# Conditioning a row between the two halves of the up products in a fused AdaLN feed-forward kernel

### What does this kernel compute?

```python
q_emb = relu(cond @ W3 + b3)                       # 128 x 256
z = (n * x + sum over tokens of x) * q_emb         # n = 32
h = relu(z @ W2c + b2)
xq = quant(h)                                      # by the row's largest value, 127 steps
x1, x3 = split(xq @ w13.T, 2)                      # 704 columns each
gated = relu(x1)**2 * x3
iq = quant(rmsnorm(gated) * norm_w)
out = x + iq @ w2.T
```

### What was edited?

In PE's program the condition of tile s + 3 is issued between part 0 and part 1 of the up products of tile s, for every step from tile 1 on. Before, it stood behind both parts. In step 0 and in the steps ahead of it the order stays as it was. No instruction is added or taken away.

```diff
@@ -449,10 +449,12 @@
                         up(s, part, 1, ps).then_inc(ready, 1)
                         if s.first_is(0) and part == 0:
                             condition(cond.ahead(-1))
+                        elif part == 0 and cond.live:
+                            condition(cond)
                 filling = s.live and s.before(DOWN_BEHIND)
                 if filling:
                     turn_hidden(s.ahead(TURN_AHEAD))
-                if cond.live and not s.first_is(-1):
+                if cond.live and (s.first_is(0) or s.before(-1)):
                     condition(cond)
                 if s.ahead(TURN_AHEAD).live and not filling:
                     turn_hidden(s.ahead(TURN_AHEAD))
```

### Where does the old version spend its time?

One profiled execution on the slowest core, in us unless ns is written; L12 is line 12 of the kernel. 1 busy time (PEld: TensorE's weight loads), 2 busy tenths in 40 slices (PEclk: granted clock), 3 DMA queues, 4 the chain that ended last, 5 costly groups with the idle time before them and its releaser, 6 DMA issues.

```text
span 193.0 us, 4196 instructions
## 1 busy us (share of the span) xinstructions
PE 177.1 (92%) x1134; PEld 159.6 (83%) x1134; DVE 162.3 (84%) x421; ACT 132.5 (69%) x236; POOL 104.4 (54%) x237
## 2 busy tenths in 40 slices
PE   7548987699999999999999999999999999999963
PEld 4228965599999998899889999899889999999862
DVE  1046579999999999999999999999999999998881
ACT  3255674777677767778877767776778887787831
POOL 1286377666655555554566655655555566635230
PEclk9955899999999999999999999999999999999998
DMA  6854000120232222222112222222222223122302
GB/s 131 313 186 166 27 27 27 30 67 20 82 85 82 82 82 82 78 69 70 57 54 79 82 82 82 82 82 82 75 66 76 79 68 103 54 80 86 113 27 85
DMA packets 14843, 15.90 MB, mean 82 GB/s; under 512 B 1648, under 2 KB 14192, under 8 KB 14832
## 3 DMA queue, kind: packets, MB, share of 16 engines
q1 hardware_dynamic: 14832, 15.77, 27.2%
HBM read 11.57 MB, written 4.19 MB: 82 GB/s over the span
## 4 chain that ended last, share of the span: by engine, by line
PE 76%; DVE 5%; POOL 5%; issue 4%; ACT 4%; DMA 4%; SPq 1%; DVEq 0%; POOLq 0%
PE ps_x L410 36%; PE ps_out L437 20%; PE ps_h L395 16%; DMA xT<-x_turned 4%; PE ps_turn_g L419 2%; DVE g L553 2%; ACT rr L514 1%; ACT r L511 1%; ACT iqT L502 1%; POOL zT L340 1%; DVE gq L602 1%; PE ps_turn_h L403 1%; POOL powers L359 1%; POOL normw_squared L344 1%; POOL total_q L337 1%
## 5 line engine op out<-in xcount | busy, mean ns | idle before, releaser
L410 PE MATMUL ps_x<-w_hi,xqT 128*128 128x352 f32 x256 | 84.6, 332 | 2.4 <-ACT xqT L520 1.4
L410 PE MATMUL ps_x<-w_lo,xqT 128*128 128x352 f32 x256 | 83.3, 327 | 0.0
L359 POOL TENSOR_TENSOR powers<-squares,minus_half 128x2 f32<-128x2 f32 x32 | 22.6, 705 | 55.8 <-DVE squares L567 55.8
L410 PEld LDWEIGHTS ps_x<-w_hi,xqT 128*128 128x128 f32 x256 | 49.1, 192 | 4.0 <-issue 2.7
L410 PEld LDWEIGHTS ps_x<-w_lo,xqT 128*128 128x128 f32 x256 | 49.1, 192 | 0.1
L534 ACT ACTIVATE gg<-g 128x704 f32<-128x704 f32 x32 | 25.4, 793 | 33.6 <-DVE g L553 33.6
L437 PE MATMUL ps_out<-w_hi,iqT 128*128 128x256 f32 x180 | 46.7, 295 | 0.9 <-ACT iqT L502 0.9
L395 PE MATMUL ps_h<-w2c_sb,zT 128*128 128x256 f32 x128 | 37.2, 416 | 7.0 <-POOL zT L340 6.8
L437 PE MATMUL ps_out<-w_lo,iqT 128*128 128x256 f32 x150 | 37.1, 282 | 0.0
L395 PEld LDWEIGHTS ps_h<-w2c_sb,zT 128*128 128x128 f32 x128 | 22.9, 198 | 15.1 <-POOL zT L340 10.9
L437 PEld LDWEIGHTS ps_out<-w_hi,iqT 128*128 128x128 f32 x180 | 34.0, 189 | 1.3 <-ACT iqT L502 1.1
(11 more groups left out here) (52 smaller groups left out, 180.1 us busy)
## 6 DMA issues: line engine op xcount, KB each, us to landing
xT<-x_turned SPq DMA_DIRECT2D x32, 128.0 KB, 2.1
x_res<-x SPq DMA_DIRECT2D x32, 128.0 KB, 2.2
out<-y SPq DMA_DIRECT2D x32, 128.0 KB, 1.9
w_raw<-w SPq DMA_DIRECT2D x2, 704.0 KB, 7.7
w_raw<-w SPq DMA_DIRECT2D x1, 768.0 KB, 4.6
normw_rows<-norm_w SPq DMA_DIRECT2D x1, 352.0 KB, 5.6
w2c_sb<-w_cond SPq DMA_DIRECT2D x1, 256.0 KB, 4.2
embed_sb<-embed SPq DMA_DIRECT2D x1, 193.0 KB, 2.4
```

Of the source, the lines that this page charges most:

```text
L359: pool.tensor_tensor(powers[:, t.j, :], squares[:, t.j, :], minus_half[:], ALU.pow).then_inc(powers_ready, 1)
L410: last = pe.matmul(ps[:, bank, 0:HB], xqT[:, t.j, k, :], w[:, part, k, cols], start=(n == 0), stop=(n == len(parts) - 1))
```

### How long did it take before?

| quantity | value |
|---|---|
| median of 3 runs | 194.97 us (193.6 to 195.36) |
| the profiled execution's own time | 195.2 us |
| its span in the profile | 193.0 us |
| mean granted clock of TensorE | 0.969 |
| PE busy | 177.1 us (92%) |
| DVE busy | 162.3 us (84%) |
| ACT busy | 132.5 us (69%) |
| POOL busy | 104.4 us (54%) |
| PE weight loads waiting for `zT` | 10.9 us in 18 waits |

### What was predicted before the run?

A two-step loop of gate, DVE's peak, POOL's zT, condition and half of up was taken to bound: 11.25 us, 5.62 a step against 5.27. Some 28 steps of 0.35 give 9.8 us, taken as 9: 204 us, range 199.5 to 208.

### Faster or slower?

Run time went up by 7.0%.

| | before | after |
|---|---|---|
| median | 195.12 us (193.6 to 195.36, 4 runs) | 208.44 us (207.96 to 208.75, 4 runs) |
| ratio, 95% interval | | 1.0701 (1.0655 to 1.0748) |
| span of the profiled execution | 193.0 us | 205.8 us |
| PE busy | 92% | 87% |
| DVE busy | 84% | 78% |

The change makes the kernel 7% slower, 13.3 us. The gate of tile 2 starts 0.9 us later than before (34.15 against 33.23), that of tile 28 12.8 us later (181.65 against 168.88), and that of tile 31 12.8 us later too. So nearly all of the loss, 11.9 us, comes from the 26 steps between (5.22 us each before, 5.67 after), and none from the end.

What follows compares the result with a forecast made beforehand.

Steps and rivals of the forecast that it cites:

- nothing is added, the order alone closes a loop: In PE's order: no work is removed, but the condition, about 1.0 to 1.1 us, goes ahead of the second up half.
- the lead of the up products: Before DVE's gate: up products lie ready early (part 1 ends about 94.8, gate starts 96.65); now the gate needs the late half.
- the loop over `zT`: Gate to peak's end 5.45 us, POOL 3.38, condition 1.13, half of up 1.29: 11.25 us over two steps.
- the step that failed: At the moved condition: its wait for POOL's zT sets the step, 5.62 us against 5.27 now.
- 28 steps of 0.35: Steady part: some 28 steps each 0.35 us longer, about 9.8 us in all.
- some steps of DVE are shorter: Same stretch: with DVE's shorter steps (5.1 to the peak's end) the loss would be nearer 6 us; 9 us was taken.
- The rival of the prediction: zT comes earlier relative to PE, PE's lead absorbs the stall: 193.5 us; chance of within 1% 0.08.

### Why the prediction had the direction right and the size wrong

**The main cause.** The condition is the product of `zT`, which POOL makes, into the PSUM bank `ps_h`. With the condition between the halves of the up products, DVE's gate waits for the condition, and the condition waits for DVE. The longer of two such waits is for `ps_h`: it is one bank, so the condition of the next row cannot start before DVE has read the last one, and DVE reads it in the middle of its step, behind the gate and the rounding. Gate to the end of the read (3.16 us), then condition and half of the up products (2.57 us from the end of the read to the next gate) make 5.73 us a step, where the kernel before took 5.23. The shorter wait is for `zT`, which POOL makes behind the powers of the row that DVE has just ended: 11.33 us for two steps, measured with the wait for `ps_h` out of the way. Either loop alone is enough to hold the kernel back. With only the read moved ahead in DVE's step the kernel took 205.38 us. With only `zT` made earlier its steps stayed at 5.71 us (213.18 us in all, with a start that this edit makes later). With both it took 196.05 us, where the changed kernel took 208.44 us and the kernel before 195.

**Right: nothing is added, the order alone closes a loop.** The instructions are the same, and PE's busy time over about 18 steps of the steady part is 95.4 us after and 94.9 before.

**Right: the lead of the up products is lost.** It was forecast that part 1, which lay ready some 2 us before the gate took it, would now come late. The gate waits for it in every step from tile 2 to tile 28.

**Right in itself, partly by luck: the loop over `zT`.** It was forecast at 11.25 us for two steps, from gate to peak, POOL's chain, condition and half of the up products. With the read of `ps_h` out of the way, two steps measured 11.33 us. The terms fit less well than the sum: gate to the end of the peak took 5.19 us for 5.45, from there to the end of `zT` 3.63 for 3.38, and condition and half of the up products 2.51 for 2.42.

**Wrong, the step that failed: this loop was taken for the only one.** The forecast said that the condition needs `zT` from POOL, priced a step by that wait alone, 5.62 us, and stopped there. The code names two waits: `zT` ready, and the row before read out of `ps_h`. The second wait had no row among the waits of the kernel before, because it was always met there; the change brought it to the path, with 10.3 us in 25 waits. It could have been sized from the kernel before, by one more row of DVE's timeline:

```profile
94.50 0.08 DVE L579 DVE_READ_ACCUMULATOR2_ANT inv<- 128x1 f32 x1
```

From the gate at 91.28 us to the end of this read are 3.30 us; with 1.13 for the condition and 1.29 for half of the up products that makes 5.72 us a step, 0.10 more than the loop over `zT`. The chip showed 5.73, again with terms that are off both ways (3.16 for 3.30, 2.57 for 2.42).

**Wrong in size, the terms.** Forecast were 9 us, measured 13.3. The sum was 9.8 (28 steps of 0.35) and was shaded down to 9, on the thought that some steps of DVE are shorter; DVE's short steps don't shorten the `ps_h` loop, which ends before the part of its step that varies: 0.8. (By the forecast's own terms the short steps give 5 us, not the 6 that it named.) Of the 28 steps 26 ran in the loop, from tile 2 to tile 28: 0.7 the other way. A step grew by 0.46 us in these 26, not by 0.35: 2.8, the largest term. This is the missing loop: with the read of `ps_h` moved ahead the same steps grew by only 0.33 us, and the kernel took 3.1 us less (208.44 to 205.38). Of that gain 1.9 us lie between the gates of tile 2 and tile 8, where the loop over `ps_h` binds already and that over `zT` not yet; from there the two differ by 0.06 us a step. The start lost 0.9 us that was put at nothing: PE waited 2.3 us for `zT` there, and ran at a granted clock of 0.50 from 30 to 34 us. The last 0.5 is the difference between the profiled executions, which lie 12.8 us apart, and the medians.

**The rival of the prediction** was that PE's lead absorbs the stall, with 193.5 us. It doesn't: a lead is spent once, and a loop takes its length in each step. The gate of tile 2 already waits 1.9 us for the up products, and the steps from there on are long.

**Why `ps_h` has no second buffer.** The row fills 256 of the 512 columns of its bank, and the kernel's tensors take eight banks. The Trainium skill, page "PSUM — Partial Sum Buffer", section "PSUM bank collisions raise a hardware error", says that accesses of two engines are to be kept apart by bank (and quadrant of partitions), not by address; so the free half of the bank is no second buffer. No run here shows it, and a second bank was not tried.

**Left open.** With both edits the changed kernel is still 1.9 us above the kernel before with the same edits (196.05 against 194.13); the spans of the two profiled executions differ by 2.6 us. Of these, 1.6 us lie between the gates of tile 2 and tile 4 (10.8 us against 9.2). There PE stands idle for 2.3 us in the changed order, until DVE has read `ps_h`, and from 40 to 44 us its granted clock is 0.5 to 0.6, near the level of 1.2 GHz, where the other kernel shows 1.00. Condition, half of the up products and down products take 5.1 us there and 3.5 later in the same run, 1.6 more. In the steady part PE's own step is 5.05 us with the condition between the halves and 5.03 with it behind them, so the split itself costs PE next to nothing. The remaining 1.0 us was not separated.

### What carries over to other kernels?

Where an instruction is moved ahead of work that another engine waits for, list every wait that it has, those that never show because they are met today above all: each that leads back to the same engine closes a loop. Size each loop as its length divided by the steps that it spans, and take the longest; a wait that the profile names can hide another one 0.1 us behind it. To tell them apart, cut each alone and then both: the one whose removal shortens the step was binding (here by only 0.06 us, 5.69 to 5.63), and only the two together show what they cost.

### What did the runs show that was not expected?

POOL and DVE hold each other up in this kernel when their elementwise products with two operands from SBUF fall together. In the run with the read of `ps_h` moved ahead, both cases stand in neighbouring steps, in the timelines of POOL and of DVE:

```profile
102.28 1.13 POOL L332 TENSOR_TENSOR zT<-xT,qemb_n 128x256 f32<-128x256 f32 x1
...
106.99 0.62 POOL L332 TENSOR_TENSOR zT<-xT,qemb_n 128x256 f32<-128x256 f32 x1
```

```profile
102.18 1.37 DVE L604 SCALAR_TENSOR_TENSOR gq<-g,powers,normw_rows 128x512 int8<-128x512 f32 x2
...
108.41 1.01 DVE L604 SCALAR_TENSOR_TENSOR gq<-g,powers,normw_rows 128x512 int8<-128x512 f32 x2
```

Together, from 102.2 us on, the two take 1.13 and 1.37 us. Apart, POOL's beside the gate, which reads one operand from PSUM, and DVE's with POOL's product ending 0.13 us into it, they take 0.62 and 1.01. The Trainium skill, page "GPSIMD Engine Reference", section "Specifications", says that GpSimd shares its SBUF interfaces with VectorE and contends with VectorE's instructions that have two SBUF inputs; the trace agrees. POOL's time goes by the order: at 102.28 us it starts 0.10 us behind DVE's rounding and takes 1.13; one step earlier its second product starts at 97.02 us, 0.07 ahead of DVE's rounding, and takes 0.62. DVE's pair is longer in both, 1.37 and 1.36 us. In the changed kernel the two fall together in most steps, and DVE's first two roundings (512 and 128 columns) take 0.675 us each on average instead of 0.565. It was not the cause of the loss through `ps_h`: the third rounding got shorter in exchange (0.34 instead of 0.71 us), and from gate to the end of the read of `ps_h` the step takes 3.16 us, against 3.30 before.
